# Half-precision parts for 22 of 36 second expert products, and the last two token tiles finished apart

## What was changed

1. For 22 units (batch 1 units 3 to 8, batch 2 units 0 to 8, batch 3 units 0 to 6) the second product is made like the first, from float16 parts in three terms. ScalarE rounds the hidden values to float16 (`round_hidden`), GpSimd subtracts to make the low part (`low_hidden`); the parts have four buffers. The weights' parts are made once, in three steps each on ScalarE (`down_hi`) and VectorE (`down_lo`); the factor 64 on them is taken out in `add_expert` through `small_gates`. The other 14 units stay in float32.
2. Unit 8 of batch 3 is computed by token tile (`down_tile`, `finish`, `deviation_tile`, `shift_tile`, `norm_tile`, `store_tile`), each tile with its own statistics and store.
3. The order lists of all engines are new. The eight `keep_warm` matmuls that stood at the end of TensorE's list now stand between the score maxima of batch 0; `minus_half` is set earlier.

The core of the diff (order lists cut to their ends, signal and wait counts left out):

```diff
-    down:3:7@6 down:3:8@2 keep_warm:0:1
+    up:3:8@0 down:3:5@5 down:3:6@2 down:3:7@1 down_tile:3:0@4 down_tile:3:1@6
...
-    norm2:2:0 gelu:3:5 gelu:3:6 gelu:3:7 gelu:3:8 norm2:3:0
+    round_hidden:3:3 gelu:3:4 round_hidden:3:4 gelu:3:5 round_hidden:3:5 gelu:3:6 round_hidden:3:6 gelu:3:7
+    norm2:0:0 norm2:1:0 gelu:3:8 norm2:2:0 norm_tile:3:0 norm_tile:3:1
...
+    low_hidden:3:6 deviation2:2:0 deviation_tile:3:0 deviation_tile:3:1
...
+        def slot_free(engine, n, e):
+            at = in_parts.index((n, e))
+            if at >= HALF_BUFS:
+                engine.wait_ge(*done("down", *in_parts[at - HALF_BUFS]))
+            return at % HALF_BUFS
...
+            def low_hidden(n, e):
+                engine.wait_ge(*done("round_hidden", n, e))
+                at = slot_free(engine, n, e)
+                engine.tensor_tensor(hidden_parts[LO][:, at, :], hidden[:, e, :], hidden_parts[HI][:, at, :],
+                                     ALU.subtract).then_inc(signal("low_hidden", n, e), 1)
...
+            def round_hidden(n, e):
+                engine.wait_ge(*done("gelu", n, e))
+                at = slot_free(engine, n, e)
+                copy(hidden_parts[HI][:, at, :], hidden[:, e, :]).then_inc(signal("round_hidden", n, e), 1)
...
+            def down_wait(n, e):
+                if (n, e) in in_parts:
+                    pe.wait_ge(*done("down_lo", 0, e // THIRD))
+                    pe.wait_ge(*done("low_hidden", n, e))
+                else:
+                    pe.wait_ge(ld_down[e // THIRD], 16)
+                    pe.wait_ge(*done("gelu", n, e))
+
+            def down_product(to, n, e, t):
+                for c in range(NF):
+                    tokens_at = slice(c * T + t * P, c * T + (t + 1) * P)
+                    start, stop = c == 0, c == NF - 1
+                    if (n, e) in in_parts:
+                        at = in_parts.index((n, e)) % HALF_BUFS
+                        mm = three(to, [part[:, at, tokens_at] for part in hidden_parts],
+                                   [part[:, e, c * D:(c + 1) * D] for part in down_parts], start, stop)
+                    else:
+                        mm = pe.matmul(to, hidden[:, e, tokens_at], down_w[:, e, c, :], start=start, stop=stop)
+                return mm
...
-                for t in range(NT):
-                    for c in range(NF):
-                        at_token = c * T + t * P
-                        mm = pe.matmul(bank[:, t * D:(t + 1) * D], hidden[:, e, at_token:at_token + P],
-                                       down_w[:, e, c, :], start=(c == 0), stop=(c == NF - 1))
+                down_wait(n, e)
+                for t in range(NT):
+                    mm = down_product(bank[:, t * D:(t + 1) * D], n, e, t)
...
+            def down_tile(n, t):
+                bank = take("down_tile", n, t)
+                down_wait(n, NE)
+                down_product(bank[:, 0:D], n, NE, t).then_inc(signal("down_tile", n, t), 1)
...
+            def finish(n, t):
+                dve.wait_ge(*done("down_tile", n, t))
+                dve.wait_ge(*done("add_expert", n, NE - 1, t + 1))
+                add_tile(n, NE, t, bank_of["down_tile", n, t][:, 0:D]).then_inc(signal("finish", n, t), 1)
...
+                dve.bn_stats(stats[1][:, n, t, :], tokens[:, n, t, :]).then_inc(signal("finish", n, t), 1)
...
+                dve.bn_aggr(mean_var[1][:, n, t, :], stats[1][:, n, t, :]).then_inc(signal("finish", n, t), 1)
...
+                add_eps(1, n, slice(t, t + 1)).then_inc(signal("finish", n, t), 1)
```

More of the change, by code:

```diff
@@ L70 @@
 BANKS = 7
+HALF_BUFS = 4
 WARM_UPS = 14
@@ new lines @@
+    project_rope:1:0@5 project_rope:1:1@6 project_qk:1:0@0 down_project:2:0@1 project_rope:2:0@2 max_group:0:0@3
+    project_rope:2:1@4 max_group:0:1@5 max_group:0:2@6 max_group:0:3@0 max_group:0:4@1 max_group:0:5@3
+    max_group:0:6@5 keep_warm:0:1 transpose_max:0:0@6 max_group:0:7@0 project_qk:2:0@1 max_group:0:8@3
+    max_group:0:9@2 max_group:0:10@5 project_v:0:0@6 max_group:0:11@0 score_group:0:0@4 max_group:1:0@6
+    score_group:0:1@3 score_group:0:2@2 score_group:0:3@4 score_group:0:4@5 max_group:1:1@3 transpose_max:0:1@0
@@ new lines @@
+    values_step:0:0 score_group:0:5@2 max_group:1:2@6 max_group:1:3@1 values_step:0:1 values_step:0:2
+    max_group:1:4@0 max_group:1:5@4 score_group:0:6@5 score_group:0:7@3 max_group:1:6@2 score_group:0:8@6
+    max_group:1:7@1 score_group:0:9@5 max_group:1:8@0 down_project:3:0@3 score_group:0:10@4 max_group:1:9@6
+    score_group:0:11@2 project_v:1:0@5 values_step:0:3 values_step:0:4 max_group:1:10@1 max_group:1:11@0
+    values_step:0:5 project_rope:3:0@6 transpose_max:1:0@4 values_step:0:6 values_step:0:7 max_group:2:0@1
@@ new lines @@
+    transpose_av:0:0@0 project_qk:3:0@2 score_group:1:0@4 score_group:1:1@3 max_group:2:1@1 score_group:1:2@6
+    score_group:1:3@5 score_group:1:4@4 transpose_attn:0:0@3 score_group:1:5@0 score_group:1:6@6 values_step:1:0
+    project_rope:3:1@1 score_group:1:7@5 project_out:0:0@4 values_step:1:1 max_group:2:2@3 max_group:2:3@0
+    score_group:1:8@1 values_step:1:2 score_group:1:9@4 max_group:2:4@6 max_group:2:5@5 max_group:2:6@2
+    score_group:1:10@1 values_step:1:3 max_group:2:7@3 project_v:2:0@4 max_group:2:8@0 score_group:1:11@6
@@ new lines @@
+    transpose_x1:0:0@1 max_group:2:9@5 values_step:1:4 up:0:0@2 max_group:2:10@1 router:0:0@6 up:0:1@3
+    max_group:2:11@0 up:0:2@5 up:0:3@1 transpose_max:2:0@2 values_step:1:5 values_step:1:6 values_step:1:7
+    up:0:4@0 max_group:3:0@3 max_group:3:1@5 max_group:3:2@2 max_group:3:3@4 max_group:3:4@6 score_group:2:0@1
+    down:0:0@0 max_group:3:5@3 score_group:2:1@5 down:0:1@2 score_group:2:2@0 score_group:2:3@1 max_group:3:6@4
+    score_group:2:4@5 transpose_av:1:0@6 score_group:2:5@0 score_group:2:6@3 values_step:2:0 values_step:2:1
@@ new lines @@
+    score_group:2:7@1 score_group:2:8@5 max_group:3:7@0 up:0:5@3 score_group:2:9@1 score_group:2:10@6
+    score_group:2:11@5 transpose_attn:1:0@4 values_step:2:2 values_step:2:3 values_step:2:4 max_group:3:8@1
+    up:0:6@4 project_out:1:0@6 max_group:3:9@0 max_group:3:10@5 up:0:7@1 project_v:3:0@6 values_step:2:5
+    values_step:2:6 values_step:2:7 max_group:3:11@3 up:0:8@4 down:0:2@1 transpose_x1:1:0@0 down:0:3@5
+    transpose_max:3:0@4 transpose_av:2:0@3 up:1:0@0 up:1:1@6 up:1:2@2 up:1:3@4 up:1:4@1 down:0:4@0
@@ new lines @@
+    transpose_attn:2:0@6 down:0:5@2 up:1:5@4 score_group:3:0@3 project_out:2:0@5 router:1:0@1 down:0:6@6
+    score_group:3:1@0 down:0:7@4 score_group:3:2@5 score_group:3:3@1 score_group:3:4@3 down:0:8@2
+    score_group:3:5@0 up:1:6@5 down:1:0@1 score_group:3:6@6 score_group:3:7@3 values_step:3:0 values_step:3:1
+    score_group:3:8@0 transpose_x1:2:0@4 score_group:3:9@6 down:1:1@3 up:1:7@2 score_group:3:10@0
+    score_group:3:11@4 down:1:2@6 router:2:0@1 up:1:8@0 down:1:3@4 values_step:3:2 values_step:3:3
@@ new lines @@
+    values_step:3:4 values_step:3:5 values_step:3:6 values_step:3:7 down:1:4@1 down:1:5@5 transpose_av:3:0@3
+    up:2:0@2 up:2:1@6 up:2:2@4 down:1:6@1 up:2:3@0 transpose_attn:3:0@5 down:1:7@2 up:2:4@6 down:1:8@3
+    project_out:3:0@1 up:2:5@4 down:2:0@5 down:2:1@0 down:2:2@2 up:2:6@1 up:2:7@6 down:2:3@4 transpose_x1:3:0@3
+    up:2:8@1 down:2:4@5 up:3:0@3 down:2:5@6 up:3:1@0 router:3:0@1 down:2:6@2 down:2:7@4 up:3:2@3 up:3:3@5
+    down:2:8@6 down:3:0@0 up:3:4@1 down:3:1@2 up:3:5@3 up:3:6@5 up:3:7@4 down:3:2@1 down:3:3@6 down:3:4@3
@@ L129 @@
[L129 to L137, removed]
-    norm2:2:0 gelu:3:5 gelu:3:6 gelu:3:7 gelu:3:8 norm2:3:0
+    attn_hi:0:0 copy_xT:0:0 attn_hi:0:1 copy_ckv:0:0 attn_hi:0:2 copy_hi_qk:0:0 copy_xT:1:0 load_ones:0:0
@@ new lines @@
+    copy_xT:2:0 copy_ckv:1:0 attn_hi:0:3 load_up:0:0 round_rope:0:0 copy_hi_qk:1:0 copy_ckv:2:0 copy_xT:3:0
+    round_rope:1:0 up_hi:0:0 up_scaled:0:0 copy_max:0:0 load_up:0:1 place_values:0:0 load_up:0:2 load_tokens:0:0
+    copy_hi_qk:2:0 exp_group:0:0 exp_group:0:1 exp_group:0:2 up_hi:0:1 copy_max:0:1 exp_group:0:3 exp_group:0:4
+    round_rope:2:0 exp_group:0:5 exp_group:0:6 exp_group:0:7 load_down:0:0 exp_group:0:8 exp_group:0:9 up_hi:0:2
+    up_scaled:0:1 exp_group:0:10 load_down:0:1 copy_ckv:3:0 exp_group:0:11 copy_max:1:0 up_scaled:0:2
@@ new lines @@
+    copy_av:0:0 down_hi:0:0 place_values:1:0 exp_group:1:0 exp_group:1:1 exp_group:1:2 exp_group:1:3
+    copy_attnT:0:0 exp_group:1:4 exp_group:1:5 copy_hi_qk:3:0 down_hi:0:1 exp_group:1:6 exp_group:1:7
+    exp_group:1:8 exp_group:1:9 norm1:0:0 exp_group:1:10 round_rope:3:0 copy_hi_x1:0:0 exp_group:1:11 gelu:0:0
+    gelu:0:1 gelu:0:2 copy_max:2:0 place_values:2:0 copy_av:1:0 gelu:0:3 gelu:0:4 exp_group:2:0 exp_group:2:1
+    exp_group:2:2 exp_group:2:3 exp_group:2:4 exp_group:2:5 exp_group:2:6 exp_group:2:7 exp_group:2:8
@@ new lines @@
+    load_down:0:2 exp_group:2:9 copy_attnT:1:0 exp_group:2:10 exp_group:2:11 gelu:0:5 gap_tangent:0:0 gelu:0:6
```

(89 more changed lines are left out.)

157 lines of the change are left out of this document (47 added, 110 removed).

## What the kernel has to compute

```python
# x: [32, 256, 128] float32; per batch of 256 tokens
x = layernorm(x + attention(x))   # 16 heads of 8, causal, a shared rotary part of 32
xt = x.reshape(T, D)                                   # D = 128, F = 256, E = 8
probs = softmax(xt @ Wg);  topv, topi = top_k(probs, 2)
topv = topv / sum(topv);   cw = zeros((T, E)).at[arange(T)[:, None], topi].set(topv)
h = gelu(einsum('td,edf->tef', xt, Wu))                # first product, every expert
y = einsum('tef,efd->ted', h, Wd)                      # second product, every expert
moe = einsum('ted,te->td', y, cw)
shared = gelu(xt @ W1) @ W2                            # a ninth "expert" with weight 1
x = layernorm(x + shared + moe)
```

## The kernel as it stood

| | before |
|---|---|
| time, median of 3 runs | 148.59 us (147.28 to 149.25) |
| the profiled execution's own time | 147.99 us |
| span of its slowest core (core 3) | 146.2 us (cores: 142.7 to 146.2) |
| TensorE matmul busy | 128.0 us, 88% |
| TensorE weight load busy | 102.5 us, 70% |
| VectorE busy | 99.2 us, 68% |
| ScalarE busy | 84.0 us, 57% |
| GpSimd busy | 53.9 us, 37% |
| chain that ended last, by engine | TensorE 66%, VectorE 17%, issue 9%, DMA 4% |
| mean granted TensorE clock, core 3 | 0.969 |

### One profiled run, no edit

The page is one execution under the profiler, slowest core; times in us unless marked ns, Lnnn a source line. Parts: engine busy times, 40 slices in busy tenths (PEclk is TensorE's granted clock), DMA queues, the critical chain, the costliest instruction groups (busy, mean ns, idle before and its releaser), DMA issues.

```text
span 146.2 us, 3511 instructions; the slowest of 8 cores (142.7 to 146.2 us)
## 1 busy us (share of the span) xinstructions
PE 128.0 (88%) x1288; PEld 102.5 (70%) x1288; DVE 99.2 (68%) x289; ACT 84.0 (57%) x167; POOL 53.9 (37%) x93
## 2 busy tenths in 40 slices
PE   6648694399997699999999999999999999999960
PEld 4337563277584475589756799869769999999950
DVE  0459999985699999959598356484313575926660
ACT  3454700782776486758579686797965562533302
POOL 8307721792357966932356002533300011001010
PEclk9999999857999999999999999999999999999996
DMA  5743312434401630000000000001000000100101
GB/s 101 154 134 92 116 54 78 134 151 115 142 0 37 180 115 0 4 2 2 4 0 0 4 5 0 2 4 32 11 0 0 4 0 0 40 0 2 36 0 36
DMA packets 6770, 6.56 MB, mean 45 GB/s; under 512 B 546, under 2 KB 5890, under 8 KB 6754
## 3 DMA queue, kind: packets, MB, share of 16 engines
q1 hardware_dynamic: 4608, 3.35, 9.2%
q10 hardware_dynamic: 2146, 3.00, 6.7%
HBM read 4.18 MB, written 0.52 MB: 32 GB/s over the span
## 4 chain that ended last, share of the span: by engine, by line
PE 66%; DVE 17%; issue 9%; DMA 4%; ACT 1%; SPq 1%; POOLq 1%; POOL 0%; ACTq 0%; DVEq 0%
PE banks L498 20%; PE banks L669 17%; PE avbank L611 9%; PE banks L592 7%; PE banks L567 6%; DVE neg_max L909 5%; DVE stacks L901 4%; PE banks L564 4%; DMA wa_in<-w_attn 4%; DVE rope_products L892 3%; DVE qk L864 1%; PE banks L621 1%; PE banks L578 1%; DVE xT_lo L363 1%; PE banks L629 1%
## 5 line engine op out<-in xcount | busy, mean ns | idle before, releaser
L840 POOL TENSOR_SCALAR_AFFINE_SELECT probs<-probs 128x256 f32<-128x256 f32 (+1 forms) x48 | 26.4, 560 | 37.2 <-ACT probs L751 36.4
L669 PE MATMUL banks<-down_in,hidden 128*128 128x128 f32 x288 | 36.6, 276 | 0.0
L909 DVE TENSOR_REDUCE neg_max<-banks 128x2 f32<-128x512 f32 (+1 forms) x48 | 31.0, 680 | 5.6 <-PE banks L567 5.4
L669 PEld LDWEIGHTS banks<-down_in,hidden 128*128 128x128 f32 x288 | 34.1, 192 | 0.8 <-DVE tokens L1046 0.6
L751 ACT ACTIVATE probs<-banks 128x512 f32<-128x512 f32 x48 | 26.8, 595 | 7.0 <-PE banks L592 6.6
L1046 DVE SCALAR_TENSOR_TENSOR tokens<-banks,gates,tokens 128x128 f32<-128x128 f32 x64 | 18.9, 343 | 11.3 <-PE banks L669 11.2
L781 ACT ACTIVATE hidden<-banks 128x512 f32<-128x512 f32 x36 | 20.2, 594 | 8.8 <-PE banks L498 8.6
L592 PE MATMUL banks<-stacks 122*128 122x128 f16 (+1 forms) x128 | 17.4, 253 | 4.7 <-issue 2.3
L498 PE MATMUL banks<-x1T_hi,up_w_hi 128*128 128x256 f16 x72 | 19.7, 273 | 0.0
L498 PE MATMUL banks<-x1T_hi,up_w_lo 128*128 128x256 f16 x72 | 19.6, 272 | 0.0
L498 PE MATMUL banks<-x1T_lo,up_w_hi 128*128 128x256 f16 x72 | 19.6, 272 | 0.0
(11 more groups left out here) (108 smaller groups left out, 191.8 us busy)
## 6 DMA issues: line engine op xcount, KB each, us to landing
up_in<-w_up ACTq DMA_DIRECT2D x3, 384.0 KB, 3.9
down_in<-w_down ACTq DMA_DIRECT2D x3, 384.0 KB, 4.4
stacks<-qk SPq DMA_DIRECT2D x8, 128.0 KB
stacks<-qk SPq DMA_DIRECT2D x8, 64.0 KB
tokens<-x ACTq DMA_DIRECT2D x1, 512.0 KB, 4.5
out<-tokens SPq DMA_DIRECT2D x4, 128.0 KB, 1.8
xT_in<-x_turned SPq DMA_DIRECT2D x1, 384.0 KB, 6.5
wa_in<-w_attn SPq DMA_DIRECT2D x1, 192.0 KB, 5.4
```

The source lines that it names most:

```text
L669: mm = pe.matmul(bank[:, t * D:(t + 1) * D], hidden[:, e, at_token:at_token + P], down_w[:, e, c, :], start=(c == 0), stop=(c == NF - 1))
L840: pool.affine_select(out=block_of, in_=block_of, compare_op=ALU.is_ge, fill=0.0, base=0, pattern=[[0, heads], [1, P]], channel_multiplier= ...
L909: dve.tensor_reduce(neg_max[:, n, t, h0:h0 + nh], bank_of["max_group", n, g].rearrange("p (h k) -> p h k", h=nh), AX_X, ALU.max, negate=Tr ...
```

## On the chip

New time over old: 0.961, so faster.

The kernel after takes 142.62 us (median of 4 runs, 142.19 to 142.99); the kernel before took 148.47 us beside it (147.28 to 149.25). The ratio is 0.961, with a 95% interval of 0.954 to 0.968: 5.85 us less. A kernel on all eight cores takes longer in some of its executions, with a lower granted clock on one half of the chip (162.51 us instead of about 145 in one run of experiment 1, with 0.81 to 0.89 on four cores); the ratios given here leave such executions out, the medians do not.

What follows compares the result with a forecast made beforehand. TensorE was taken as the limit where the change acts. From 148.6 us, less 4.6 for float16 parts and 0.8 for the tail, plus 0.9 for new waits, it predicted 144.1 us, range 140.8 to 148.2.

Steps and rivals of the forecast that it cites:

- The saving of the float16 form: Second products on TensorE: twelve float16 matmuls in 0.68 us instead of 0.89, saving 0.21 us a unit, 4.6 for 22.
- The other half of TensorE's cost of a unit: TensorE, per unit in parts: 0.66 us beside the second product's 0.68, about 1.3 us together.
- I count nothing for the new orders: Order lists of all engines: the new orders were given no gain or loss in the sum.
- New waits of TensorE: TensorE: 0.9 us taken back from the gain for new waits.
- The strongest way to end slower: GpSimd's subtraction takes 1.6 us beside VectorE, holding TensorE 0.3 us longer per unit, 6.6 in all, ending near 150 us.
- Rounding on ScalarE: ScalarE, hidden values of 128x512: at most the 594 ns of gelu each, some 13 us in all.
- The tail: End of kernel: second tile no longer waits for first; a 343 ns add and similar small steps leave, 0.8 us saved.

Runs made afterwards that it cites:

- experiment 1: The kernel after with all second products in float32 again, new orders and last-unit token tiles kept: 145.21 us, ratio to the kernel before 0.980.

## Looking back

### Why the prediction was right, and where it was wrong

Forecast: 144.1 us, in a range of 140.8 to 148.2, faster by over 2%. Measured: 142.62 us, 148.47 before. The direction and the range held, and the largest term was right; three others were mis-sized or missing. That the number came within 1.5 us is partly luck: 2.2 us of gain that were counted as nothing and 1.0 us of waiting that was not counted offset each other in part.

**The main cause of the outcome** is TensorE time, which sets the end, from two sources. The first is the float16 form: 0.67 us for twelve matmuls instead of 0.89 us for eight float32 ones, 22 times. With all 36 units in float32 but orders and tiles as in the kernel after, the kernel took 145.21 us (ratio to the kernel before 0.980, where the whole change has 0.961); with GpSimd's part of the work cut to almost nothing, TensorE passed from its first float32 second product to its last in 66.4 us against 71.4 us with all units in float32, 5.0 us less. Net of the waits that GpSimd's work brings it is 3.0 us: with the last unit whole in both, the kernel took 142.53 us with the parts and 145.52 us without them, on one chip. The second is the order of attention's value steps: the new orders alone, with no unit in parts and the last unit whole, took 145.52 us against 147.38 us before on the same chip (ratio 0.985), and the same kernel with 13 of the joined value steps moved apart took 149.83 us against 147.40 us on its chip (ratio 1.013).

**The saving of the float16 form** was forecast as 0.21 us a unit and 4.6 us; it measured 0.22 us and 4.9 us by the rate, 5.0 us by the stretch. Reading the price of a small float16 matmul from the score groups, whose matmuls have the same 128 columns, was the sound step. The other half of TensorE's cost of a unit, 0.66 us for `up`, stood in the forecast without a row; the chain of the kernel before bears it out (six `up` matmuls in 0.65 us).

**"I count nothing for the new orders" was the step that failed.** They are worth 1.5% by the timed ratio (0.8 to 2.2%), 2.2 us. The gain was readable ahead, in the chain of the kernel before, core 3:

```profile
102.41 0.36 PE avbank L611 x8
102.76 1.09 PE banks L669 x8
...
107.20 0.57 PE avbank L611 x8
...
108.53 0.57 PE avbank L611 x16
```

A value step alone takes 0.57 or 0.36 us, the last two of batch 3, both of the shorter kind and next to each other, take 0.57 us where apart they would take 0.72, and the float32 unit behind a value step takes 1.09 us instead of 0.89; and the new list has 16 such neighbours, the old one 5. In the stretch from the first float32 second product to the last, the new orders alone take 71.4 us instead of 74.6 us, and separating the value steps brings it to 74.8 us again. By the Trainium skill, page "TensorEngine Tiling (Array Packing)", section "Key Properties", changing the tiling mode drains TensorE. The traces agree in that a change has a price, though they don't show a drain as such: the value steps use 32-column weights at four places, the other steps in this stretch 128-column weights, and each separation cost 0.31 us. Part of the orders' gain is given back at the start: the first float32 second product starts 0.8 us later after the change than before it (medians of eight cores). On the cores that were granted the full clock up to there it does not start later (62.9 to 63.4 us after, 62.1 to 63.7 us before); on the others the granted clock was 0.50 for 3 to 7 us of the first 35, and five cores had such a stretch after, four before. Whether the moves at the start bring that about stays open.

**New waits of TensorE** were taken as 0.9 us, with no mechanism. They measured 1.9 us in the stretch between the float32 second products, all between 117 and 122 us: two VectorE steps of 16 columns lasted 1.18 and 1.11 us instead of 0.17 us, because GpSimd's subtractions of 1.16 us ran at the same time, and TensorE lost 1.6 us waiting for a bank; a third such step, `shift`, lasted 1.11 us and delayed the transposes of the last batch by 0.3 us. One of the two 16-column steps, `small_gates`, is new with the change, and the forecast had no term for new work on VectorE. With GpSimd's subtractions cut to 16 columns the kernel took 140.40 us (ratio 0.951), the two steps 0.17 us each, and the stretch was 66.4 us instead of 68.3. With fills of the same length in their place it took 141.00 us and the stretch was 67.0 us; the step with two SBUF inputs was free and the step with one was still held. By the Trainium skill, page "SBUF — State Buffer", section "Who interferes with whom", VectorE and GpSimd share one pair of SBUF ports, held for a whole instruction: a VectorE step with two SBUF inputs meets only GpSimd instructions that read SBUF, a `tensor_scalar` in its two-port mode meets any. By that rule a fill frees `gates`, and holds `small_gates` if that step runs in the two-port mode; the trace agrees, with 0.18 and 0.99 us, though it does not show the mode.

**The strongest way to end slower** was that GpSimd's subtraction would take 1.6 us because VectorE runs beside it. It took 1.16 us. The two engines do meet, but the one that was slowed is VectorE, in its small steps; the adds that read PSUM kept their 342 ns. Rounding on ScalarE, taken as 594 ns at most, took 619 ns; TensorE's trace shows no wait for it.

**The tail** was put at 0.8 us; the traces show 0.6 us (5.4 instead of 6.0 us from the start of the last float32 matmul to the end), and with the last unit made whole again it is 6.0 us. Timed runs do not resolve it.

With the terms as measured, the sum is 148.5 - 4.9 (parts) + 1.9 (wait) - 2.2 (orders) - 0.6 (tail) = 142.7 us; the orders' term is from timed runs and already holds the later start, the others are from traces.

### What to carry to other kernels

Where TensorE sets the end, a new order of its steps is a change of its work as well: count how often steps of another tiling stand between full-array steps in the old and the new list, and price each separation from the chain, with the step behind included. When work moves to a free GpSimd, look not at its own busy share but at which small VectorE steps with SBUF operands will run beside it, and whether TensorE waits for what stands behind them. And a stretch between two fixed instructions of one engine, here the same to 0.1 us on all eight cores of the kernel before, tells terms apart that the timed runs can't. Before a later start is laid to a new order, the granted clock of each core says how much of it is clock.

### What the runs showed of the hardware that was not expected

- A VectorE step of 128x16 elements lasted 1.18 us beside a GpSimd subtraction of 1.16 us, and 0.17 us without it; beside a GpSimd fill of 1.2 us the form with two SBUF inputs took 0.18 us and the form with one took 0.99 us.
- A float32 unit of eight matmuls took 1.09 us on TensorE behind value steps with 32-column weights and 0.89 us behind full-array steps, though the listed duration of its matmuls (median 275 ns) was the same.
- In the kernel after the granted clock was 0.50 from 17.4 to 24.2 us on one core, which reached its first float32 second product at 67.4 us, and 1.00 on another, which reached it at 63.4 us; TensorE was busy 6.11 and 6.33 of the 10 us from 10 to 20 us there.
